# A graph network's narrow passes: two of the five one-hot blocks of each group are made on ScalarE

**Profiler page.** The page is one execution under the profiler, slowest core; times in us unless marked ns, Lnnn a source line. Parts: engine busy times, 40 slices in busy tenths (PEclk is TensorE's granted clock), DMA queues, the critical chain, the costliest instruction groups (busy, mean ns, idle before and its releaser), DMA issues.

```text
span 8101.2 us, 209736 instructions
## 1 busy us (share of the span) xinstructions
PE 7112.9 (88%) x77871; PEld 6662.9 (82%) x77871; DVE 6475.0 (80%) x12236; ACT 2239.4 (28%) x7389; POOL 5200.6 (64%) x4569
## 2 busy tenths in 40 slices
PE   5999985999999999999995399998699996899994
PEld 5999984777777777777774399998699996899994
DVE  7888875999999999999996677776577774677774
ACT  0000004666666666666664100000000000000000
POOL 3555557888888888888886555555555555455554
PEclk9999997999999999999997699999799998899997
DMA  2222213555555555555554211111111111111110
GB/s 88 85 88 84 88 52 86 160 158 158 159 160 160 160 160 160 160 158 158 158 160 133 64 46 49 49 46 38 36 49 49 46 48 28 47 45 49 49 45 22
DMA packets 738223, 757.29 MB, mean 93 GB/s; under 512 B 153760, under 2 KB 698336, under 8 KB 738112
## 3 DMA queue, kind: packets, MB, share of 16 engines
q1 hardware_dynamic: 592640, 667.34, 24.9%
q0 software_dynamic: 140528, 86.77, 7.2%
q10 hardware_dynamic: 5008, 2.59, 0.1%
HBM read 239.80 MB, written 519.73 MB: 94 GB/s over the span
## 4 chain that ended last, share of the span: by engine, by line
PE 54%; DVE 22%; issue 19%; POOL 4%; DMA 1%; DVEq 1%; ACT 0%; another core or an unknown queue 0%; ACTq 0%; POOLq 0%; SPq 0%
PE ps L826 51%; DVE amax_room L1235 6%; DVE spare L1240 3%; DVE flat L1262 3%; POOL got L460 2%; DVE flat L957 2%; DVE stt L957 2%; DVE spare L1244 1%; PE ps L873 1%; DVE wide_buf L957 1%; POOL wide_buf L460 1%; PE ps L884 1%; POOL flat L460 0%; PE ps L866 0%; DVE msg L1140 0%
## 5 line engine op out<-in xcount | busy, mean ns | idle before, releaser
L460 POOL DMA_INDIRECT msg<-feat,cidx x1680 | 1659.9, 988 | 1625.9 <-PE ps L826 1152.1
L826 PE MATMUL ps<-parts,wide_buf 128*128 128x160 bf16 x30240 | 2135.2, 233 | 295.7 <-DVE wide_buf L1124 267.9
L826 PEld LDWEIGHTS ps<-parts,wide_buf 128*128 128x128 bf16 x30240 | 2104.0, 98 | 313.7 <-issue 312.8
L460 POOL DMA_INDIRECT hsrc<-feat,aidx x1568 | 1917.7, 1223 | 461.0 <-issue 444.1
L826 PE MATMUL ps<-parts,flat 128*128 128x160 bf16 x30240 | 2123.6, 233 | 23.4 <-issue 21.5
L826 PEld LDWEIGHTS ps<-parts,flat 128*128 128x128 bf16 x30240 | 2094.3, 98 | 38.2 <-issue 36.0
L873 PEld LDWEIGHTS ps<-wsb,zT 102*128 102x128 f32 x9408 | 1463.2, 190 | 220.4 <-ACT zT L693 199.0
L873 PE MATMUL ps<-wsb,zT 102*128 102x192 f32 (+1 forms) x9408 | 1540.5, 313 | 101.1 <-ACT zT L693 100.7
L957 DVE TENSOR_TENSOR raw<-ps,amask 128x960 f32<-128x960 f32 x448 | 741.8, 1657 | 887.1 <-PE ps L826 502.5
L660 ACT ACTIVATE cidx<-sidx 128x10 int32 (+1 forms) x224 | 46.8, 211 | 3804.7 <-DMA msg<-feat,cidx 3074.5
L460 POOL DMA_INDIRECT msg<-in_x,cidx x560 | 571.1, 1020 | 553.7 <-PE ps L826 315.9
(11 more groups left out here) (221 smaller groups left out, 5219.3 us busy)
## 6 DMA issues: line engine op xcount, KB each, us to landing
state_tab<-flat SPq DMA_DIRECT2D x784, 512.0 KB
raw<-quot_tab SPq DMA_DIRECT2D x224, 576.0 KB
run_tab<-run SPq DMA_DIRECT2D x224, 224.0 KB
top_tab<-spare SPq DMA_DIRECT2D x392, 128.0 KB
msg<-feat,cidx POOLq DMA_INDIRECT x1680
hsrc<-feat,aidx POOLq DMA_INDIRECT x1568
efs<-in_ef SPq DMA_DIRECT2D x392, 34.0 KB
msg<-in_x,cidx POOLq DMA_INDIRECT x560
```

Source lines behind the costliest of these rows:

```text
L460: return pool.indirect_dma_start(dest, None, table, rows_at(idx))
L826: last = nc.tensor.matmul(block.rearrange("p (c q) -> p c q", q=Q), hot[s][:, m, t * P:(t + 1) * P], parts[:, m, part], start=m == 0 and p ...
```

**Starting point.**

| what | us |
|---|---|
| time, median of 3 (lowest, highest) | 8101.43 (8096.14, 8105.33) |
| profiled execution: its own time / span in the profile | 8103.07 / 8101.2 |
| busy: TensorE matmul, VectorE, ScalarE, GpSimd | 7112.9, 6475.0, 2239.4, 5200.6 |
| busy from 200 to 1400 us (pass 0 and what follows it): TensorE, VectorE, ScalarE | 1055.48, 917.41, 113.66 |
| busy from 4700 to 5600 us (in pass 1): TensorE, VectorE, ScalarE | 896.81, 680.08, 10.14 |
| share of the chain that ended last: TensorE's line 826 | 51% |

**Task.**

```python
# layer 0 (pass 0)
m = jnp.tanh(x[src] * edge_weight[:, None])
agg = jax.ops.segment_sum(m, dst, num_segments=x.shape[0])
...
# layer 2 (pass 1)
h = jax.ops.segment_max(inputs[src] * timestamp, dst, num_segments=inputs.shape[0])
...
# layer 3 (passes 2 and 3)
agg = jax.ops.segment_sum(x[src], dst, num_segments=n_nodes)
```

**Patch.** In each group VectorE makes blocks 0 to 2 only. ScalarE makes blocks 3 and 4, each by two operations through a buffer of its own: the absolute difference of quotient and number, then relu(1 - difference). It does so a group ahead: block 3 first, then the tanh of the group before (pass 0), then the index list, then block 4. TensorE and the load of the next quotients wait for both engines' parts (`hot` and `rest`). At the entry of a pass ScalarE makes both blocks of groups 0 and 1; in passes 0 and 1 it waits there for VectorE's signal (`s_enter`).

```diff
+HM = MB - 2
...
+        apart = sb("apart", [P, R * P], BF)
...
                         if (more_first, more_second)[s]:
                             sp.wait_ge(q["hot"][1 - s], done + j + 1 + s)
+                            sp.wait_ge(q["rest"][1 - s], done + j + 1 + s)
                             sp.sem_inc(s_sp, 1)
                             load_quot(2 * j + 3 + s, 1 - s)
...
+            def differences(n, j, s, first, ready=True):
+
+                act.wait_ge(q["quot"][s], 16 * (n * HALF + j + 1))
+                if not first:
+                    act.wait_ge(q["pick"][s], (n * HALF + j) * A)
+                if ready:
+                    act.wait_ge(q["rest"][1 - s], n * HALF + j + s)
+
+            def block(s, m):
+                if parted[0]:
+                    act.wait_ge(s_apart, parted[0])
+                nc.scalar.activation(apart[:], quot[:, s, :], ACT.Abs, bias=count[:, m:m + 1], scale=-1.0).then_inc(s_apart, 1)
+                parted[0] += 1
+                act.wait_ge(s_apart, parted[0])
+                ins = nc.scalar.activation(hot[s][:, m, :], apart[:], ACT.Relu, bias=1.0, scale=-1.0)
+                if m < MB - 1:
+                    parted[0] += 1
+                    return ins.then_inc(s_apart, 1)
+                return ins.then_inc(q["rest"][s], 1)
...
+            def narrow_group(n, j, s, more):
+                b, jb = 1 - s, j - 1 + s
+                if more:
+                    differences(n, j + s, b, False)
+                    for m in range(HM, MB - 1):
+                        block(b, m)
+                if n == 0:
+                    act.wait_ge(q["mul"][b], jb + 1)
+                    nc.scalar.activation(val[:, b], val[:, b], ACT.Tanh).then_inc(q["act"][b], 1)
+                if more:
+                    act.wait_ge(q["got"][b], (n * HALF + jb + 1) * (16 * A))
+                    next_indices(2 * j + s + 1, b)
+                if more:
+                    block(b, MB - 1)
...
+            def narrow_pass(n):
                 for s in range(2):
                     next_indices(s, s)
...
+                apart_start()
+                if n < 2:
+                    act.wait_ge(s_enter, n + 1)
+                differences(n, 0, 0, n == 0, n > 0)
+                for m in range(HM, MB):
+                    block(0, m)
...
                 def fetch(j, s, first):
                     pe.wait_ge(q["hot"][s], done + j + 1)
+                    pe.wait_ge(q["rest"][s], done + j + 1)
...
-                    for m in range(MB):
+                    for m in range(HM):
                         last = v.tensor_scalar(hot[s][:, m, :], quot[:, s, :], count[:, m:m + 1], None, ALU.is_equal)
                     last.then_inc(q["hot"][s], 1)
...
-                link(v.memset(run[:, 1, U - 1, :], 0.0))
+                v.memset(run[:, 1, U - 1, :], 0.0).then_inc(s_enter, 1)
+                dve.wait_ge(s_enter, n + 1)
                 one_hots(0, 0, n == 0)
```

More of the change, by code:

```diff
@@ L289, in gnn_program @@
         s_share = sem("s_share")
-        NARROW = ("idx", "quot", "hot", "pick", "read", "got", "mul", "act", "run", "put")
+        s_enter = sem("s_enter")
+        s_apart = sem("s_apart")
+        s_count = sem("s_count")
+        NARROW = ("idx", "quot", "hot", "rest", "pick", "read", "got", "mul", "act", "run", "put")
         narrow = {k: ring(f"n_{k}") for k in NARROW}
@@ L346, in narrow_pass @@
                 sp.wait_ge(q["hot"][0], done + 1)
+                sp.wait_ge(q["rest"][0], done + 1)
                 load_quot(2, 0)
@@ new lines, in _, with apart_start @@
+            parted = [0]
+            def apart_start():
+                parted[0] = 0
+                act.sem_clear(s_apart)
+            def narrow_group(n, j, s, more):
[12 more added lines that the diff above has]
+                    block(b, MB - 1)
@@ L668, in index_pass, with narrow_open @@
+            def narrow_open(n):
+                differences(n, 0, 1, n == 0)
+                for m in range(HM, MB):
+                    block(1, m)
+            def narrow_pass(n):
                 for s in range(2):
                     next_indices(s, s)
[L670 to L679, removed]
@@ L681, in _ @@
-            act.wait_ge(s_sidx, 16)
[L682 to L686, removed]
+                apart_start()
+                if n < 2:
+                    act.wait_ge(s_enter, n + 1)
+                differences(n, 0, 0, n == 0, n > 0)
+                for m in range(HM, MB):
+                    block(0, m)
+                apart_start()
+                narrow_open(n)
@@ new lines, in narrow_pass @@
+                narrow_group(n, 0, 1, True)
+                with act.Fori(1, HALF - 1) as j:
+                    apart_start()
+                    for s in range(2):
+                        narrow_group(n, j, s, True)
+                apart_start()
+                narrow_group(n, HALF - 1, 0, True)
+                narrow_group(n, HALF - 1, 1, False)
+                if n == 0:
+                    act.wait_ge(q["mul"][1], HALF)
+                    nc.scalar.activation(val[:, 1], val[:, 1], ACT.Tanh).then_inc(q["act"][1], 1)
@@ L687, in _ @@
+            act.wait_ge(s_sidx, 16)
+            act.wait_ge(s_count, 1)
+            narrow_pass(0)
             asked(st3[:], st2[:], ACT.Sqrt)
@@ L770, in _ @@
             asked(st3[:], st2[:], ACT.Sqrt)
-            index_pass(1)
+            narrow_pass(1)
             dense(0)
@@ L774, in _ @@
             for n in (2, 3):
-                index_pass(n)
+                narrow_pass(n)
                 dense(2 * n - 3)
@@ L1052, in _ @@
             dve.end_ifs()
-            link(v.tensor_copy(count[:], counti[:]))
+            v.tensor_copy(count[:], counti[:]).then_inc(s_count, 1)
+            dve.wait_ge(s_count, 1)
             srcf, trial = quot_src, junk[:]
```

**Predicted.** TensorE was taken to set the pace in the four narrow passes. 8101 us plus 22 us at the pass entries minus 6 us given back in pass 0 made 8117 us, range 8097 to 8134.

**Outcome.** The edit hardly moved the run time (+0.25%).

| | time, us | ratio to the kernel before (95% interval) |
|---|---|---|
| kernel before, 16 runs | 8101.06 (8090.66 to 8108.2) | |
| with the change, 16 runs | 8120.9 (8117.74 to 8122.93) | 1.0025 (1.0017 to 1.0033) |
| with the change, later, beside the experiments | 8123.36 against 8097.22 | 1.0031 (1.0019 to 1.0043) |

The account below looks back on a forecast made before the run.

Parts of the forecast that it names:

- the steady groups gain nothing: Steady groups of the four narrow passes: TensorE's 270 matmuls take 18.84 us, so 1.5 us less VectorE work gives nothing.
- ScalarE's price: Each ScalarE block operation on 2,304 columns: 2.15 us at 0.85 ns a column; two blocks some 9.3 us with waits.
- The entry: Start of each of four narrow passes: TensorE waits for ScalarE's blocks, 5.6 us later each, about 22 us in all.
- from the same moment: At each pass's start, VectorE's three blocks and ScalarE's two begin together; TensorE waits for both, 5.6 us later.
- the lighter VectorE gives 6 us back in pass 0: Pass 0: where VectorE is held up before TensorE's start, 1.5 us less work gives some back, 6 us in all.
- The strongest way to the other side: Pass 0: VectorE's lateness makes most of TensorE's extra 40 us, half goes; 8083 us possible; over 0.2% faster: 0.09.
- Its second condition: At the pass starts: quotients land early enough to hide most of the entry, needed for the faster 8083 us.

**Why the prediction was right, and which terms were off.**

The main cause: at the entry of each of the four narrow passes TensorE waits for ScalarE's two blocks of group 0, which nothing hides, instead of for VectorE's five. In the traces of the two kernels this start came 5.02, 4.91, 3.79 and 3.21 us later in the four passes, 16.9 us of the measured 20 us. With that entry alone put into the kernel before, the kernel took 16.5 us more (8086.47 against 8069.98 us); with that entry alone taken out of the changed kernel, 6.4 and 7.8 us more than the kernel before were left in two measurements (8103.66 against 8097.22 us, and 8077.79 against 8069.98 us).

**That the steady groups gain nothing** was right. In pass 2 TensorE's 270 matmuls of a group took 18.84 us before and after, and the blocks were ready 5.6 us early before and 7.2 us early after. Leaving two blocks out in the steady groups without giving them to another engine gave 8097.90 us against 8097.22: the 1.5 us of VectorE's time in a group are worth nothing that could be measured (a ratio of 1.0003, 0.9994 to 1.0012).

**ScalarE's price** was estimated at 2.15 us for an operation, from 0.21 us for 10 columns and 0.58 us for 448, and at 9.3 us for two blocks with their waits. Measured were 2.214 us for the first kind (the absolute difference), 2.123 us for the second (relu), and 8.9 to 9.0 us from the first operation to TensorE's start. The Trainium skill, "ScalarE: Activation LUTs", section "What ACT_TABLE_LOAD costs", gives 280 ns + 0.833 ns a column for an operation whose bias is read from one value per partition and 186 ns + 0.833 ns a column for one with fixed scale and bias. For 2,304 columns the estimate from these figures is 2.20 and 2.11 us, and this trace agrees within 1%. The same page's "Table sets: the hidden batching unit" says that relu and abs are in every table set; the trace agrees, with no table load at either of the two lines, and 21 in all before and after.

**The entry** was put at 5.6 us in each of the four passes, 22 us in all; 16.9 and 17.4 us were measured in two pairs of traces. The mechanism held; what was measured is a quarter below the forecast. The step that was mis-sized is that ScalarE and VectorE begin "from the same moment". In passes 2 and 3 ScalarE waits for the quotients alone and began 1.24 and 1.82 us before VectorE's memset, so those two passes lost only 3.79 and 3.21 us. In passes 0 and 1, where the two did begin together, the loss was 5.02 and 4.91 us; the rest of the excess is that two blocks took ScalarE 9.0 us and not 9.3.

**That the lighter VectorE gives 6 us back in pass 0** was wrong. The step was that VectorE, where it is held up, makes TensorE late there. In the steady part of pass 0 the traces show no wait of TensorE for a block but one of 0.2 us; its gaps there lie inside the groups, after the blocks are complete (33.4 us of idle time in 81 gaps from 130 to 1190 us in the kernel before, 29.6 us in 79 with two blocks left out). Leaving the blocks out gave nothing back, and its interval allows at most 4.9 us. Instead of 6 us given back, 3 us more than the entries' 16.9 us were lost between 8101.06 and 8120.9 us, and 6 to 9 us more in the later measurements. The two errors, 5 us too much for the entry and 6 us given back that didn't come, nearly cancelled: that 8117 us stood so close to 8120.9 is in part luck.

**The strongest way to the other side** was that VectorE's lateness makes most of the 40 us that TensorE loses in pass 0. It fell too: with two of the five blocks left out, the gaps in pass 0 were 50.4 us against 51.8 us. Its second condition, quotients that land early enough to hide most of the entry, held in part: it hid 1.24 and 1.82 us in passes 2 and 3.

What stays open: whether ScalarE's steady work costs a few microseconds, and why. With the entry undone the ratio was 1.0011 (1.0002 to 1.0020) and 1.0009 (1.0000 to 1.0018), with the blocks left out 1.0003 (0.9994 to 1.0012); the intervals overlap, so even its size is only likely.

**What to carry to other kernels.**

Work that is moved to a less busy but slower engine is paid for where the pipeline is empty, here 17 us at four entries: price the first turn of every loop by the slower engine's whole time, and keep that turn on the fast one. Before relieving an engine, look at what the pacing engine waits for: VectorE, busy four fifths of the time but with its blocks ready microseconds before they were needed, gave nothing back here. A quick test of the gain's upper bound is to leave the work out altogether and time that.

**What the runs showed of the hardware that was not expected.**

TensorE stops inside a group of 270 matmuls whose one-hot blocks are complete: 50 to 54 us of such gaps in pass 0 of the four kernels on one chip, and 18 to 27 us in their passes 1 to 3 together. In the two kernels that were traced on another chip it was 31 and 43 us in pass 0 and 10 and 15 us in the others. What pass 0 has beside the others is the tanh, the gathers of slices and the reductions; no run told these apart, and none shows whether the cause lies in TensorE's own instructions.

The kernel before took 8069.98 us beside one pair of runs and 8097.22 us beside the others, a distance larger than the effect studied, so only ratios taken side by side mean anything here. The gaps seem to make most of that distance. The changed kernel with the entry undone was traced on both chips: the executions took 8083.15 and 8103.66 us, 20.5 us apart, and their gaps were 58.1 and 76.4 us, 18.3 us apart.

A one-hot block of 2,304 columns costs ScalarE 4.3 us in two operations and VectorE 0.75 us in one. The Trainium skill, "ScalarE: Activation LUTs", section "Rules for kernel authors", advises VectorE for simple functions such as relu and max, and gives it up to about three times the speed per element in bf16. Here each operation of ScalarE took 2.8 to 3 times as long as VectorE's one, in line with that; because the comparison needs two of them, the block took 5.8 times as long.
